# Four bisection passes of seven probes instead of three of fifteen, in a four-layer graph network

### What does this kernel compute?

```python
def reference(x, adj, ...):
    # layer 1
    deg = jnp.sum(A, axis=0) + jnp.sum(A, axis=1) - jnp.diagonal(A)
    L = jnp.diag(deg) - A
    L_norm = d_inv_sqrt[:, None] * L * d_inv_sqrt[None, :]
    _, U = jnp.linalg.eigh(L_norm)
    agg = jnp.einsum('mn,bnd->bmd', U.T, features)
    h = jax.nn.relu(agg @ W1 + b1)
    out = h @ W2 + b2
    return jnp.einsum('nm,bmd->bnd', U, out)
...
    x = _layernorm(x + _L0_gnn_ref(x, adj, ...), axis=-1)   # two linear maps with batch norms
    x = _layernorm(x + _L1_gnn_ref(x, adj, ...), axis=-1)   # the eigenvectors
    x = _layernorm(x + _L2_gnn_ref(x, ...), axis=-1)        # attention over edges
    x = _layernorm(x + _L3_gnn_ref(x, adj, ...), axis=-1)   # two graph convolutions and four LSTMs
    return x
```

### What was edited?

Seven probes in place of fifteen and four passes in place of three. The widths of the small buffers follow the number of probes, and TensorE's sum of the first pass stands behind step 9 of layer 0's first stage instead of behind step 16.

```diff
-PROBES = 15
-PASSES = 3
+PROBES = 7
+PASSES = 4
...
-COUNTED = B // TPG
+COUNTED = 9
...
-        small4 = [OT[:, ((RUN + 1) * 2 + RUN + 6) * LANE:][:, k * 64:k * 64 + 60] for k in range(4)]
+        small4 = [OT[:, ((RUN + 1) * 2 + RUN + 6) * LANE:][:, k * 64:k * 64 + 4 * PROBES] for k in range(4)]
...
-                inv, rat = small4[2][:, 0:30], small4[3][:, 0:30]
-                last_ratio = small4[3][:, 30:60]
+                inv, rat = small4[2][:, 0:2 * PROBES], small4[3][:, 0:2 * PROBES]
+                last_ratio = small4[3][:, 2 * PROBES:4 * PROBES]
...
-                link(v.tensor_reduce(small4[0][:, 0:0 + 60], changes[:, 0:4 * LANE].rearrange("p (a x) -> p a x", x=2 * HALVES), AX.X, ALU.add))
-                link(v.tensor_reduce(small4[1][:, 0:0 + 60], changes[:, 4 * LANE:].rearrange("p (a x) -> p a x", x=2 * HALVES), AX.X, ALU.add))
+                link(v.tensor_reduce(small4[0], changes[:, 0:4 * LANE].rearrange("p (a x) -> p a x", x=2 * HALVES), AX.X, ALU.add))
+                link(v.tensor_reduce(small4[1], changes[:, 4 * LANE:].rearrange("p (a x) -> p a x", x=2 * HALVES), AX.X, ALU.add))
```

### What does the profiler show before the change?

One profiled execution on the slowest core, in us unless ns is written; L12 is line 12 of the kernel. 1 busy time (PEld: TensorE's weight loads), 2 busy tenths in 40 slices (PEclk: granted clock), 3 DMA queues, 4 the chain that ended last, 5 costly groups with the idle time before them and its releaser, 6 DMA issues.

```text
span 1193.9 us, 17786 instructions
## 1 busy us (share of the span) xinstructions
PE 1024.5 (86%) x4559; PEld 768.8 (64%) x4559; DVE 890.3 (75%) x3856; ACT 613.0 (51%) x1931; POOL 259.0 (22%) x796
## 2 busy tenths in 40 slices
PE   5888777777778867596799999999999999999996
PEld 3666666666666533275688988778744445668885
DVE  6999988888888989999687565876544435455776
ACT  2433333333334979674784331215696546556555
POOL 6444444444443120200000000000000000000396
PEclk9999999999999989898799999999999999999998
DMA  5000000000000000000100000000000000000013
GB/s 170 1 1 1 2 1 2 2 1 2 1 1 1 1 1 1 0 2 1 71 2 1 1 1 1 1 1 1 1 0 1 1 0 1 1 1 0 2 52 90
DMA packets 11670, 12.50 MB, mean 10 GB/s; under 512 B 688, under 2 KB 9136, under 8 KB 11312
## 3 DMA queue, kind: packets, MB, share of 16 engines
q1 hardware_dynamic: 11568, 11.37, 3.2%
HBM read 7.17 MB, written 4.19 MB: 10 GB/s over the span
## 4 chain that ended last, share of the span: by engine, by line
PE 52%; DVE 32%; ACT 8%; issue 6%; POOL 1%; DVEq 1%; ACTq 0%; POOLq 0%
PE bank L1988 13%; PE bank L1996 9%; PE bank L1612 6%; DVE RT L557 4%; DVE sm L557 3%; PE bank L1860 2%; PE bank L1847 2%; ACT OT L1555 2%; DVE sm L747 2%; PE bank L1898 2%; PE bank L1886 2%; DVE scr L552 2%; ACT H L1384 2%; PE bank L1933 1%; PE bank L1836 1%
## 5 line engine op out<-in xcount | busy, mean ns | idle before, releaser
L1612 PE MATMUL bank<-RT 128*128 128x128 f32 (+62 forms) x504 | 173.0, 441 | 77.2 <-DVE RT L557 74.4
L1612 PEld LDWEIGHTS bank<-RT 128*128 128x128 f32 x504 | 126.7, 311 | 126.0 <-DVE RT L557 123.8
L1988 PE MATMUL bank<-H,wih_sb 128*128 128x256 f32 (+2 forms) x624 | 203.0, 474 | 2.1 <-ACT OT L1555 2.1
L1555 ACT ACTIVATE OT<-bank,bsum 128x256 f32<-128x256 f32 (+2 forms) x312 | 150.7, 566 | 92.6 <-PE bank L1996 77.2
L1988 PEld LDWEIGHTS bank<-H,wih_sb 128*128 128x128 f32 x624 | 117.3, 190 | 79.2 <-issue 49.0
L1341 ACT ACTIVATE colw<-buf,mt 128x1 f32<-128x1 f32 x126 | 37.1, 294 | 177.3 <-POOL mt L432 177.3
L495 POOL TENSOR_TENSOR lnt<-stx 128x16 f32<-128x16 f32 x3 | 1.0, 337 | 548.6 <-DVE stx L1257 548.6
L1996 PE MATMUL bank<-OT,whh_sb 128*128 128x256 f32 (+2 forms) x384 | 113.8, 439 | 3.7 <-DVE OT L1246 3.7
L1996 PEld LDWEIGHTS bank<-OT,whh_sb 128*128 128x128 f32 x384 | 72.0, 190 | 39.1 <-issue 13.6
L1612 PE MATMUL bank<-RT,buf 128*128 128x127 f32 (+62 forms) x252 | 84.7, 434 | 0.5 <-DVE buf L557 0.4
L1234 DVE TENSOR_TENSOR OT<-OT 128x256 f32<-128x256 f32 (+2 forms) x48 | 23.8, 496 | 73.3 <-ACT OT L1555 73.3
(11 more groups left out here) (504 smaller groups left out, 2472.9 us busy)
## 6 DMA issues: line engine op xcount, KB each, us to landing
out<-X SPq DMA_DIRECT2D x16, 256.0 KB, 2.3
wih_sb<-wih SPq DMA_DIRECT2D x1, 1024.0 KB, 5.0
whh_sb<-whh SPq DMA_DIRECT2D x1, 1024.0 KB, 7.1
mat<-mats SPq DMA_DIRECT2D x1, 704.0 KB, 4.7
adj_sb<-adj SPq DMA_DIRECT2D x1, 64.0 KB, 2.0
adjT_sb<-adj_t SPq DMA_DIRECT2D x1, 64.0 KB, 1.9
X<-x SPq DMA_DIRECT2D x4, 0.5 KB, 10.4
col<-cols SPq DMA_DIRECT2D x1, 23.0 KB, 1.8
```

The lines of the kernel that those rows point to most:

```text
L1555: ins = a.activation(cut(to, w), cut(gate_bank(w, h, j), w), GATE_FN[j], bias=bsum[:, 4 * (w - 1) + j:4 * (w - 1) + j + 1])
L1612: return t.matmul(dst, column.to_broadcast([N, N]), sel, start=True, stop=True)
L1988: ins = t.matmul(cut(gate_bank(w, h, j), w), wih_sb[:, w - 1, j * D:(j + 1) * D], x_in, start=(w < SKIPS or i == 0 or j in (0, 2)), stop=( ...
```

### How fast was the old version?

| | |
|---|---|
| time, median of 3 (lowest to highest) | 1193.22 us (1192.99 to 1194.65) |
| profiled execution, its span | 1195.62 us, 1193.9 us |
| PE busy | 1024.5 us (86%) |
| DVE busy | 890.3 us (75%) |
| ACT busy | 613.0 us (51%) |
| chain that ended last | PE 52%, DVE 32%, ACT 8%, issue 6% |
| the three passes start (L839) | 385.5, 432.1, 470.2 us |
| the last pass's last instruction (L907) starts | 508.1 us |
| statistics in the second round (L634) | 540.1 to 573.0 us |

### Did it help?

The kernel now needs 1.7% less time.

The changed kernel took 1172.77 us (median of 4 runs, 1172.28 to 1175.46) against 1193.74 us of the kernel before on the same chip: a ratio of 0.9828, 95% interval 0.9812 to 0.9843. In a later comparison it took 1174.88 us against 1193.43 us, 0.984 (0.9818 to 0.9863). The forecast was 1183 us, 1179.5 to 1187.5: faster, as forecast, but by 21 us instead of 10, and outside the range.

A forecast was written before the change was run, and what follows sets the result against it. The prediction took VectorE to bound the kernel where the change acts. Bisection would end 18 us earlier, but waiting for layer 0 at the first root would shrink the gain to 10.4 us: 1183 us, range 1179.5 to 1187.5.

The forecast's parts named there:

- the price of a pass: VectorE's bisection with 7 probes: 13 us less, a pass of 25 us instead of 38; bisection ends at 490, 18 us earlier.
- the standstill at the sum: At the first pass's earlier count, after 408.9 us: TensorE stands still about 5 us, ScalarE loses about 2.8 of them.
- the new wait: At the first root: VectorE comes at 544 us instead of 562; the old 11.61 us slack becomes a wait of VectorE.
- layer 0's pace: ScalarE's layer 0 copies to 547.4 us, table load 1.28, root 0.24: 549.0, with 2.8 lost 551.8; gain shrinks to 10.4.

### Why was the prediction right in direction and too small?

**The main cause.** Seven probes make a bisection pass 24.8 us long instead of 38, and TensorE's sum of the first pass now comes as soon as VectorE is ready. VectorE, the engine that the end waited for, finishes the bisection at 488.2 us instead of 508.3 and comes to the root of layer 0's first norm at 542.1 instead of 562.2, 20.1 us earlier. It waits there 3.0 us for layer 0, which leaves 17.1 of the measured 21 us. The shorter passes alone give nothing that shows: with the sum put back behind step 16, VectorE waited 18.2 us for it and the kernel took 1192.49 us, a ratio to the kernel before of 0.9982 to 1.0001. The earlier sum alone was not tried; the wait that it could take away from the kernel before is 2.86 us.

**Right: the price of a pass.** The forecast worked out 25 us from two row lengths (1.04 ns an element) and an estimate of 4.5 us for the smaller instructions; measured 24.8. The first pass was forecast to ask at 413.7 us and asked at 412.7, and the bisection ended 20.1 us earlier instead of 18.

**Right: the standstill at the sum.** With the sum moved forward TensorE comes to it before VectorE's counts are there. Forecast were about 5 us of TensorE standing still and 2.8 lost by ScalarE; measured 3.64 and 2.95.

**Right: the new wait.** The forecast had VectorE come to the first root early and wait there for layer 0's copies, table load and root. It does, 3.0 us. With a whole pass left out (24.8 us less on VectorE) the kernel took 1174.0 us, no faster: VectorE spent the time waiting for layer 0, 19.0 us at its copies and 8.2 at the root.

**Wrong: layer 0's pace was taken from the old trace.** The step that failed said that layer 0 would end 2.8 us later, at its old 547.4 us plus what is lost at the sum, and so give the root at 551.8. It ended 4.0 us earlier, at 543.4, and gave it at 545.1. That is 6.7 us of the forecast's error of 10, and its cause is on an engine that the forecast did not look at. GpSimd computes layer 0's two batch norms in 13 instructions of one or two elements in a partition each, and ScalarE's next stage waits for them. Before, they ran beside VectorE's passes and took 8.4 and 9.9 us; after, 5.4 and 3.9, 8.95 us less. Of these 3.62 went to the standstill at the sum, which put off the first batch norm by that much, and 1.33 to the stages between and behind the two; 4.0 were left. In the kernel before, GpSimd's one-element instructions in the second batch norm lasted 1.92 and 2.12 us and ended 0.05 us behind two-input VectorE instructions of 1920 elements; without such a neighbour they last 0.19. In the first one they ended in the same way with VectorE's instructions of 480 elements. With the sum back in its old place, so that only VectorE's instructions differed, layer 0 still ended 8.4 us earlier.

That VectorE's instructions do it was tried by itself on the second batch norm. Two extra VectorE instructions of two inputs, 2.0 us each, put beside the second batch norm, made two of GpSimd's instructions 2.01 and 1.93 us long and the batch norm 7.4 us; two reductions of one input, just as long, left it at 3.9. The Trainium skill, SBUF — State Buffer, section "Who interferes with whom", says that VectorE and GpSimd share a pair of memory ports, that a VectorE instruction with both inputs in that memory contends with what GpSimd reads, and that a reduction does not on this chip; the trace agrees, with 1.93 against 0.19 us. The same section of the Trainium skill also counts the fast mode of one-input instructions among those that contend. Beside a one-input VectorE instruction of 1920 elements that took 1.16 us (half the 2157 ns of the two-input ones) a GpSimd instruction of 0.58 us took 1.38, which agrees, but this was not tried alone. Nor was the size of the output: the two extra instructions of two inputs write 1792 elements each and the reductions 112, so that it is the inputs that count rests on the Trainium skill there and not on these runs.

**Off by 3 us more: the clock behind it, which did not repeat.** The forecast let everything behind the eigenvectors move along unchanged. In the two profiles, of before and after, it also got 3.1 us shorter, because TensorE ran two stretches at full clock that before were granted 0.84 and 0.80 of it on the average, part of them at the lower level of 1.2 GHz. Ahead of the first one TensorE had stood 2.86 us waiting for VectorE, as it does in the changed kernel. The changed kernel profiled again had both back, at 0.85 and 0.81, and needed 610.7 us for that part against 611.0 before and 607.9 in its first profile. So these 3 us differ from run to run of one kernel. In that second profile the root came at 543.9 us, 18.3 earlier than before the change, and the end 18.6 earlier. What the change is shown to give is the 17 to 18 us at the root; the medians differ by 21.0 us in one comparison and 18.55 in the other, and how much of the rest belongs to the change stays open. The Trainium skill, TensorE: Matmul & The Clock Gate, section "What's actually happening", says that the clock is set by how busy TensorE has been recently and that the slow start of a kernel varies from run to run. Here it was a stretch in the middle of the kernel that varied, 0.85 against 1.00 after the same wait, and why one run kept the clock and the other did not stays open.

**Left open.** With the sum one step later, TensorE no longer stood still and VectorE took the root at 541.7 us without a wait, 2.2 to 3.4 us earlier than in the changed kernel's two profiles; the time, 1172.25 us against 1172.77 and 1174.88, does not settle whether that reaches the end. The 3.0 us that the first batch norm got shorter were not tried by themselves either.

### What carries over to other kernels?

When a shorter chain is limited by the work beside it, do not take that work's pace from the old trace: ask which of its instructions run next to those that change, and compare their lengths with the same instructions elsewhere (1.92 us against 0.19 for one element stood in the trace of before). A shorter pass is worth little while the answer it asks for sits behind other work in another engine's program order, so move the two together. And before a few microseconds are credited to a change, look at whether the granted clock of stretches it does not touch repeats in a second run.

### What did the runs show of the hardware that was not expected?

One two-input VectorE instruction of 1920 elements holds up a one-element GpSimd instruction for its whole length, 1.92 to 2.12 us instead of 0.19, and a chain of dependent GpSimd instructions loses this again at each step that meets one: 9.9 us instead of 3.9 for 13 of them, lost at four steps, three of which lay beside two-input instructions. Shorter VectorE instructions hold it up less: beside those of 480 elements (0.66 us) the first batch norm took 8.4 us, beside 224 elements (0.39 us) 5.4 and 5.2. After the same wait of 2.86 us TensorE ran the same eight matmuls in 1.97 us in one run of a kernel and in 3.20 in another.
